# Attention block on eight cores: the opening reordered, loads reissued in another order

## The chip, the cores and the metric

The kernel runs on all 8 cores of one Trainium2 chip (trn2). Its time is the device time of the slowest core, in microseconds (us). Each core has TensorE (PE, matmuls; PEld is its weight load), VectorE (DVE), ScalarE (ACT), GpSimd (POOL) and the queue engine SyncE (SP), which run side by side and wait for one another through semaphores. Cores 0 to 3 lie on one die, 4 to 7 on the other.

## The reference

For each of 4 sequences of 1024 rows of 128 float32 values: the rows are normalised, causal attention with 16 heads of 64 follows, then a gated feed-forward layer of 384 hidden values; each part has a normalisation of its result and a residual.

```python
xn = layernorm(x)                                     # (4, 1024, 128)
q, k, v = xn @ wq[h].T, xn @ wk[h].T, xn @ wv[h].T    # 16 heads of 64
w = softmax(where(causal, q @ k.T / 8, -1e9))
att = concat_h(w @ v) @ wo.T
x = x + layernorm(att)
xn = layernorm(x)
ff = (silu(xn @ wg.T) * (xn @ wu.T)) @ wd.T           # weights: integers / 127
out = x + layernorm(ff)
```

## The kernel before

**Work of one core.** Two cores share a sequence. A core holds all 1024 rows for keys and values (8 tiles of 128) and takes every second row as its own queries: 512, in 4 blocks of 128. Its rows are laid out so that the first 64 of each tile are its own.

**Two parts for every operand.** Matmuls are in float16. So each operand is held as a high part (rounded) and a low part (what rounding left): ScalarE makes the high part from a PSUM bank (line 837), VectorE the low one (`scalar_tensor_tensor`, lines 959 and 962), and a product takes three matmuls (`product3`, lines 530 to 532): high by high, high by low, low by high. Both parts of a head's queries and keys are stacked over 128 partitions in `qs_all` and `ks_all`; the first pair of heads gets them directly (tasks `kd`, `qd`, with doubled weights `w_twice`), the other seven by DMAs on the SP queue (lines 482 to 510). Spare rows of these buffers hold constants of the mask, loaded by `spare(b)` for each of three buffers.

**Tasks.** TensorE's order is the list `ITEMS`: `START`, a regular part, `END`. A task ("misc", kind, u, half) is `x` (transposes of a normalised half of the rows), `k`, `q`, `kd`, `qd` (projections of a pair of heads u), `v` (values of four heads, two tiles in one bank), `m` (row maxima of a head, turned onto one partition by four matmuls with an identity, line 565) or `o` (a pair's output turned). ("s", h, c) is one of five banks of scores of head h for the row maxima (lines 617 and 619), which VectorE reduces (line 980). Banks 2 to 4 hold diagonal tiles and need copies of queries and keys (`copies`, lines 967 and 970). ("st", h, j) is one of five slots of transposed scores (lines 640 to 643), whose exponential (846) and high part (853) ScalarE makes; GpSimd or VectorE makes the low part (1158, 1000). ("pv", h, i) is the product with the values. The maxima of a head must be done before its slots: `m` stands between.

**What sets the order.** All five engines follow orders written out by hand. VectorE's is `START_DVE` and onward, ScalarE's is that of `ITEMS`, GpSimd's is written out at the end of its block. PSUM banks of misc tasks are given by `FIRST_BANKS`; a task waits until its bank's previous content has been read. Three low parts of the opening (`STAGED`) are made by GpSimd, which can't read PSUM: ScalarE makes a second, float32 copy (line 839) and GpSimd subtracts (line 1165).

**Opening.** SP issues x (two halves), the identity, the constants of buffer 0, and the bulk of the key, query and value weights (pairs 1 to 7, 448 KB each, line 463), then two small key tables, the other constants, the output and gate weights and the residual rows. ScalarE issues the three first weight slices. Up to 14 matmuls of zeros warm TensorE (line 734). VectorE takes statistics of both halves of x (917 to 927), GpSimd makes rstd (1119), VectorE normalises eight tiles (941), TensorE transposes them (524). GpSimd scales first weights (1125), makes their low parts (1131), and later splits the slices of pair 1 (1147 to 1151) in the order value, key, query; before the first of these it waits for all three bulk loads. It also masks one key tile for the values (`xv`, 1173 and 1174), which the first value projection waits for. The value projection ("v", 0, 0) stands behind the second score bank of head 0.

## Time and profile before

Three runs took 169.71 us in the median (169.36 to 171.47). The profiled execution took 171.18 us.

| core | 0 | 1 | 2 | 3 | 4 | 5 | 6 | 7 |
|---|---|---|---|---|---|---|---|---|
| span, us | 168.2 | 163.9 | 169.4 | 166.2 | 165.9 | 164.9 | 164.9 | 163.7 |

| core 2, span 169.4 us | PE | PEld | DVE | ACT | POOL |
|---|---|---|---|---|---|
| busy us | 146.4 | 106.6 | 135.1 | 127.3 | 108.6 |
| share | 86% | 63% | 80% | 75% | 64% |

A span runs from the first to the last instruction of a core. Busy shares are means over stages with different limits. PE's busy time is partly modelled, since matmuls are pipelined. In a row of a timeline the bracket tells how long the engine had stood idle and what ended that. The chain of waits follows the work that ended last back to its releasers. The granted clock of TensorE is given as a share of 2.4 GHz: 1.00 is 2.4 GHz, 0.50 is 1.2 GHz.

### The profile page before, as it was taken

The numbers are of one execution on the slowest core, as the hardware profiler recorded it, in microseconds if no ns is written. First come the engines' busy times: TensorE is split into PE (matmuls) and PEld (weight loads), VectorE is DVE, ScalarE is ACT, GpSimd is POOL, SyncE is SP. The second block draws the span as 40 slices with busy tenths as digits, with TensorE's granted clock in tenths as the row PEclk, the third lists the DMA queues.
The fourth block names the chain that finished last, engine by engine and source line by source line (L and its number), as shares of the span: only waits on it lengthen the run. The fifth ranks groups of instructions, "written<-read, shape, count | busy, mean of one in ns | idle before, by whom it ended". The sixth has DMA issues, their size and how long they took to land.

```text
span 169.4 us, 5336 instructions; the slowest of 8 cores (163.7 to 169.4 us)
## 1 busy us (share of the span) xinstructions
PE 146.4 (86%) x1991; PEld 106.6 (63%) x1991; DVE 135.1 (80%) x323; ACT 127.3 (75%) x263; POOL 108.6 (64%) x160
## 2 busy tenths in 40 slices
PE   7579096879899999997999999999999998997940
PEld 2223062635786778686868877786888896863720
DVE  1884419989989989798789979888998865878684
ACT  4036047987799999899799989989998999541730
POOL 1450472959886898699559978967776982015161
PEclk9987959999999999999999999999999999999995
DMA  4999998670940382077009503910950000000002
GB/s 127 208 274 183 201 169 156 169 167 21 230 113 4 80 200 64 4 177 169 0 6 225 119 5 86 232 30 4 226 120 0 4 6 0 6 0 0 4 0 62
DMA packets 13178, 16.31 MB, mean 96 GB/s; under 512 B 1632, under 2 KB 9184, under 8 KB 13152
## 3 DMA queue, kind: packets, MB, share of 16 engines
q1 hardware_dynamic: 12720, 15.77, 41.5%
q8 instruction: 16, 0.26, 0.6%
q10 hardware_dynamic: 432, 0.20, 0.4%
q14 instruction: 10, 0.08, 0.2%
HBM read 5.60 MB, written 0.26 MB: 35 GB/s over the span
## 4 chain that ended last, share of the span: by engine, by line
PE 52%; DVE 15%; DMA 11%; issue 6%; POOL 6%; ACT 5%; SPq 3%; DVEq 0%; POOLq 0%; ACTq 0%
DMA w_raw<-wv 8%; PE st_ps L640 7%; PE st_ps L642 5%; POOL p_lo L1158 4%; PE s_ps L617 4%; PE o_ps L679 4%; PE o_ps L675 4%; PE o_ps L676 4%; DVE part_max L980 4%; PE s_ps L619 3%; PE misc_ps L532 3%; PE misc_ps L530 3%; PE misc_ps L531 3%; DMA ks_all<-k_lo 2%; PE misc_ps L565 2%
## 5 line engine op out<-in xcount | busy, mean ns | idle before, releaser
L1158 POOL TENSOR_TENSOR p_lo<-p_f,p_hi 128x448 f16<-128x448 f32 (+1 forms) x67 | 71.1, 1073 | 20.0 <-ACT p_hi L853 19.3
L980 DVE TENSOR_REDUCE part_max<-s_ps 128x1 f32<-128x512 f32 (+1 forms) x80 | 53.5, 681 | 9.6 <-PE s_ps L619 8.6
L846 ACT ACTIVATE p_f<-st_ps 128x448 f32<-128x448 f32 (+1 forms) x80 | 45.1, 564 | 6.0 <-PE st_ps L643 5.6
L853 ACT CAST p_hi<-p_f 128x448 f16<-128x448 f32 (+1 forms) x80 | 46.5, 584 | 0.0
L640 PE MATMUL st_ps<-qs_all,ks_all 128*128 128x512 f16 (+7 forms) x128 | 32.9, 285 | 0.8 <-ACT p_f L846 0.5
L676 PE MATMUL o_ps<-v_ext,p_hi 128*128 128x64 f16 x300 | 32.9, 193 | 0.0
L675 PE MATMUL o_ps<-v_ext,p_hi 128*128 128x65 f16 x300 | 32.9, 192 | 0.0
L679 PE MATMUL o_ps<-v_ext,p_lo 128*128 128x65 f16 x300 | 29.8, 194 | 0.0
L642 PE MATMUL st_ps<-qs_all,ks_all 65*128 65x448 f16 (+6 forms) x112 | 29.1, 274 | 0.0
L675 PEld LDWEIGHTS o_ps<-v_ext,p_hi 128*128 128x128 f16 x300 | 27.8, 98 | 1.6
L676 PEld LDWEIGHTS o_ps<-v_ext,p_hi 128*128 128x128 f16 x300 | 26.1, 97 | 1.8
L679 PEld LDWEIGHTS o_ps<-v_ext,p_lo 128*128 128x128 f16 x300 | 24.0, 97 | 0.0
L643 PE MATMUL st_ps<-qs_all,ks_all 128*128 128x64 f16 x128 | 23.5, 193 | 0.0
L617 PE MATMUL s_ps<-ks_all,qs_all 128*128 128x512 f16 (+1 forms) x64 | 20.6, 327 | 2.5 <-DVE part_max L980 1.4
L643 PEld LDWEIGHTS st_ps<-qs_all,ks_all 128*128 128x128 f16 x128 | 12.6, 98 | 5.2
L1119 POOL TENSOR_TENSOR rstd<-veps,minus_half 128x2 f32<-128x2 f32 (+1 forms) x8 | 6.4, 795 | 14.5 <-DVE veps L927 14.5
L619 PE MATMUL s_ps<-ks_all,qs_all 128*128 128x128 f16 x128 | 15.1, 221 | 0.5 <-DVE part_max L980 0.5
L640 PEld LDWEIGHTS st_ps<-qs_all,ks_all 128*128 128x128 f16 x128 | 11.9, 98 | 3.3 <-ACT p_f L846 1.0
L619 PEld LDWEIGHTS s_ps<-ks_all,qs_all 128*128 128x128 f16 x128 | 10.3, 99 | 3.0 <-DVE part_max L980 0.9
L962 DVE SCALAR_TENSOR_TENSOR v_ext<-misc_ps,v_ext 128x512 f16<-128x512 f32 x13 | 8.9, 687 | 3.8 <-ACT v_ext L837 3.8
L1147 POOL TENSOR_SCALAR w_raw<-w_raw 128x128 f32<-128x128 f32 x21 | 6.5, 309 | 8.4 <-DMA w_raw<-wv 8.4
L642 PEld LDWEIGHTS st_ps<-qs_all,ks_all 65*128 65x128 f16 x112 | 10.8, 97 | 0.9
(218 smaller groups left out, 341.3 us busy)
## 6 DMA issues: line engine op xcount, KB each, us to landing
ks_all<-k_hi SPq DMA_DIRECT2D x14, 256.0 KB, 3.5
qs_all<-q_hi SPq DMA_DIRECT2D x14, 192.0 KB, 3.4
ks_all<-k_lo SPq DMA_DIRECT2D x14, 128.0 KB, 3.2
qs_all<-aux_q SPq DMA_DIRECT2D x3, 384.0 KB, 10.5
qs_all<-q_hi SPq DMA_DIRECT2D x14, 64.0 KB, 3.5
qs_all<-q_lo SPq DMA_DIRECT2D x14, 64.0 KB, 2.0
ks_all<-aux_k SPq DMA_DIRECT2D x3, 256.0 KB, 14.1
x_sb<-xk SPq DMA_DIRECT2D x2, 256.0 KB, 4.2
```

The source lines that it names most:

```text
L617: last = mm(o[:, 0:full * P], q[:, 0, rows], k[:, 0, t0 * P:(t0 + full) * P], start=True, stop=True)
L619: last = mm(o[:, (t - t0) * P:(t - t0 + 1) * P], q[:, 1 + t % 2, rows], k[:, 1, t * P:(t + 1) * P], start=True, stop=True)
L640: mm(o, k[:, 0, key], q[:, 0, q0:ROWS], start=True, stop=False)
L642: mm(o[:, GROUP:], k[0:HEAD + 1, 1, key], q[0:HEAD + 1, 3, q1:ROWS], start=False, stop=False)
L643: last = mm(o[:, 0:GROUP], k[:, 1, key], q[:, 3, q0:q1], start=False, stop=True)
L675: mm(o, chunk(p_hi, t), value(t)[:, HEAD:2 * HEAD + 1], start=start, stop=False)
L676: mm(o[:, 0:HEAD], chunk(p_hi, t), value(t)[:, 0:HEAD], start=False, stop=False)
L679: return mm(o, chunk(p_lo, t), value(t)[:, HEAD:2 * HEAD + 1], start=False, stop=stop)
L846: nc.scalar.activation(p_f[:, j, 0:SLOT_WIDTH[j]], st_ps[:, (h * NS + j) % 2, 0:SLOT_WIDTH[j]], ACT.Exp).then_inc(exp_done, 1)
L853: nc.scalar.copy(slot_part(p_hi, h, j), p_f[:, j, 0:SLOT_WIDTH[j]]).then_inc(hi_done, 1)
L980: nc.vector.tensor_reduce(part_max[:, h % 2, cols], s_ps[:, n % 2, 0:len(parts) * keys].rearrange("p (i k) -> p i k", k=keys), AX_X, ALU.m ...
L1158: gp.tensor_tensor(slot_part(p_lo, h, j), p_f[:, j, 0:SLOT_WIDTH[j]], slot_part(p_hi, h, j), ALU.subtract).then_inc(lo_done["pool"], 1)
```

## The change

Nothing that is computed changes. What moves:

- **TensorE's order** (`START`): all five score banks of head 0, with the projections of pair 1 between them, stand ahead of the first value projection; the four value projections stand between the slots of head 0. `qd` of head 1 is ahead of the first score bank.
- **VectorE's order** (`START_DVE`): follows it; the copies of queries and keys are items of their own.
- **Staged low parts**: those of head 1's keys and query in place of two value tasks and one key task.
- **GpSimd**: the low part of the key weights and the scaling of the value weights come ahead of the first rstd, the low part of the query weights between the two, the low part of the value weights after the last normalised tile. Pair 1 is split in the order key, query, value, each from a load of its own (64 KB slices, `w_second_in`); the three bulk loads (pairs 2 to 7) are waited for later.
- **SP's order of loads**: slices of pair 1 ahead; bulk weights behind the constants of buffer 1; the constants of buffer 2, the output and gate weights and the residual rows are issued after the stackings of pairs 1, 2 and 3 (`late_loads`).
- **Layout**: x, the residual rows and the output have one contiguous row for each partition, which the host lays out.
- **Warm-up**: 22 matmuls and not 14, and six of 128 columns between the transposes.
- The constants of a buffer are waited for at the third score bank and not at the first.

```diff
@@ -102,7 +102,7 @@
     for n, w in ((7, 1), (10, 0), (6 if u % 2 else 13, 2)):
         POOL_WEIGHTS[divmod(2 * (u - 3) * NS + n, NS)] = (w, u)
 POOL_WEIGHTS = dict(sorted(POOL_WEIGHTS.items()))
-POOL_ORDER = [(2, 1), (1, 1), (0, 1), (1, 2)] + list(POOL_WEIGHTS.values())
+POOL_ORDER = [(1, 1), (0, 1), (2, 1), (1, 2)] + list(POOL_WEIGHTS.values())
 OUTPUT_WEIGHTS = {("st", 2, 2): 0, ("st", 6, 2): 1, ("st", 9, 2): 2, ("st", 12, 2): 3}
@@ -110,7 +110,8 @@
 FIRST_WEIGHTS = [1, 0, 2]
-WARM_UP = 14
+WARM_UP = 22
+WARM_BETWEEN = {(0, 1): 1, (0, 2): 1, (0, 3): 1, (1, 1): 1, (1, 2): 1, (1, 3): 1}
 KEEP_WARM = (23, 4, 1)
 POOL_H = 4
 K_BUFS = 3
@@ -129,21 +130,24 @@
 START = (
     misc_items(("x", 0, 0), ("x", 1, 0), ("kd", 0, 0), ("kd", 0, 1), ("qd", 0, 0), ("kd", 1, 0), ("kd", 1, 1))
-    + [("s", 0, 0), ("s", 0, 1)] + misc_items(("v", 0, 0), ("qd", 1, 0)) + [("s", 0, 2)] + misc_items(("v", 0, 1))
-    + [("s", 0, 3), ("s", 0, 4)] + misc_items(("k", 1, 0), ("m", 0, 0), ("k", 1, 1)) + [("st", 0, 0), ("s", 1, 0)]
-    + [("st", 0, 1), ("s", 1, 1)] + misc_items(("q", 1, 0)) + [("st", 0, 2), ("s", 1, 2)]
-    + [("st", 0, 3), ("s", 1, 3), ("st", 0, 4), ("s", 1, 4)] + misc_items(("v", 0, 2), ("m", 1, 0), ("v", 0, 3))
+    + misc_items(("qd", 1, 0)) + [("s", 0, 0), ("s", 0, 1)] + misc_items(("k", 1, 0)) + [("s", 0, 2)]
+    + misc_items(("k", 1, 1)) + [("s", 0, 3)] + misc_items(("q", 1, 0)) + [("s", 0, 4)] + misc_items(("m", 0, 0))
+    + [("s", 1, 0), ("s", 1, 1), ("st", 0, 0)] + misc_items(("v", 0, 0)) + [("st", 0, 1), ("s", 1, 2)]
+    + misc_items(("v", 0, 1)) + [("st", 0, 2), ("s", 1, 3)] + misc_items(("v", 0, 2)) + [("st", 0, 3), ("s", 1, 4)]
+    + misc_items(("v", 0, 3)) + [("st", 0, 4)] + misc_items(("m", 1, 0))
 )
 START_DVE = (
-    misc_items(("x", 0, 0), ("x", 1, 0), ("kd", 0, 0), ("kd", 0, 1), ("qd", 0, 0)) + [("s", 0, c) for c in range(NM)]
-    + misc_items(("kd", 1, 0), ("kd", 1, 1), ("qd", 1, 0)) + [("s", 1, 0)] + misc_items(("k", 1, 0))
-    + [("s", 1, 1), ("s", 1, 2), ("s", 1, 3), ("s", 1, 4)] + misc_items(("q", 1, 0), ("v", 0, 2), ("v", 0, 3))
-    + misc_items(("v", 0, 0), ("v", 0, 1), ("k", 1, 1), ("m", 0, 0), ("m", 1, 0)) + [("st", 0, j) for j in range(NS)]
+    misc_items(("x", 0, 0), ("x", 1, 0), ("kd", 0, 0), ("kd", 0, 1)) + [("copy_k", 0, 0)] + misc_items(("qd", 0, 0))
+    + [("s", 0, 0), ("copy_q", 0, 0), ("s", 0, 1), ("s", 0, 2), ("s", 0, 3), ("s", 0, 4)]
+    + misc_items(("k", 1, 0), ("k", 1, 1), ("q", 1, 0)) + [("s", 1, 0), ("copy_k", 1, 0), ("copy_q", 1, 0), ("s", 1, 1)]
+    + misc_items(("v", 0, 0)) + [("s", 1, 2)] + misc_items(("v", 0, 1)) + [("s", 1, 3)] + misc_items(("v", 0, 2))
+    + [("s", 1, 4)] + misc_items(("v", 0, 3), ("kd", 1, 0), ("kd", 1, 1), ("qd", 1, 0), ("m", 0, 0), ("m", 1, 0))
+    + [("st", 0, j) for j in range(NS)]
 )
-STAGED = [("v", 0, 0), ("v", 0, 1), ("k", 1, 1)]
-assert sorted(START) == sorted(START_DVE)
+STAGED = [("kd", 1, 0), ("kd", 1, 1), ("qd", 1, 0)]
+assert sorted(START) == sorted(i for i in START_DVE if not i[0].startswith("copy"))
@@ -203,7 +207,7 @@
-FIRST_BANKS = [0, 1, 2, 3, 4, 5, 0, 2, 1, 3, 4, 2, 3, 0, 5, 4, 1]
+FIRST_BANKS = [0, 1, 2, 3, 4, 5, 0, 1, 2, 3, 4, 5, 0, 1, 4, 5, 0]
 BANK = FIRST_BANKS + [n % 2 for n in range(len(FIRST_BANKS), len(MISC) - 1)] + [2]
@@ -431,8 +436,7 @@
         def stage(*task):
-            buf = (out_sb, zn, x1)[STAGED.index(task)].rearrange("p i c -> p (i c)")
-            return buf.rearrange("p (t e) -> p t e", e=HEAD) if task[0] == "v" else buf
+            return (out_sb, zn, x1)[STAGED.index(task)].rearrange("p i c -> p (i c)")
         def first_raw(w):
             raw = w_raw[:, w, 0, :]
@@ -444,9 +448,9 @@
         @block.sync
         def _(sp):
-            xv = xk.rearrange("(t p) d -> p t d", p=P)
             for g in range(2):
-                sp.dma_start(x_sb[:, g * 4:(g + 1) * 4, :], xv[:, g * 4:(g + 1) * 4, :]).then_inc(x_in[g], 16)
+                sp.dma_start(x_sb[:, g * 4:(g + 1) * 4, :].rearrange("p t d -> p (t d)"), xk[:, g * CH:(g + 1) * CH]
+                             ).then_inc(x_in[g], 16)
             sp.dma_start(ident[:, :], ident_in).then_inc(const_in, 16)
             def spare(b):
@@ -458,18 +462,30 @@
                 sp.dma_start(ks_all[HEAD:P, two, 1, :], aux_k.unsqueeze(1).to_broadcast([HEAD, 2, SEQ])
                              ).then_inc(spare_in[b], 16)
+            def second(w):
+                sp.dma_start(w_raw[:, w, 1, :], (wq, wk, wv)[w][:, P:2 * P]).then_inc(w_second_in[w], 16)
+
+            second(1)
+            second(0)
             spare(0)
-            for w in FIRST_WEIGHTS:
-                sp.dma_start(w_raw[:, w, 1:, :].rearrange("p u c -> p (u c)"), (wq, wk, wv)[w][:, P:]).then_inc(w_in[w], 16)
+            second(2)
             sp.dma_start(key_cols_sb[:, :], key_cols).then_inc(key_in, 16)
             sp.dma_start(key_ones_sb[:, :], key_ones).then_inc(key_in, 16)
             spare(1)
-            sp.dma_start(w_raw[:, 3, :, :].rearrange("p u c -> p (u c)"), wo).then_inc(w_in[3], 16)
-            spare(2)
-            for f, src in enumerate((wg, wu, wd)):
-                sp.dma_start(f_int[:, f, :], src).then_inc(f_in, 16)
-            sp.dma_start(xo_sb[:, :, :], xo.rearrange("(i p) d -> p i d", p=P)).then_inc(xo_in, 16)
-
+            for w in FIRST_WEIGHTS:
+                sp.dma_start(w_raw[:, w, 2:, :].rearrange("p u c -> p (u c)"), (wq, wk, wv)[w][:, 2 * P:]
+                             ).then_inc(w_in[w], 16)
+
+            def late_loads(u):
+
+                if u == 1:
+                    spare(2)
+                    sp.dma_start(w_raw[:, 3, :, :].rearrange("p u c -> p (u c)"), wo).then_inc(w_in[3], 16)
+                elif u == 2:
+                    for f, src in enumerate((wg, wu, wd)):
+                        sp.dma_start(f_int[:, f, :], src).then_inc(f_in, 16)
+                elif u == 3:
+                    sp.dma_start(xo_sb[:, :, :].rearrange("p i d -> p (i d)"), xo).then_inc(xo_in, 16)
             for u in range(1, PAIRS):
                 b = u % K_BUFS
@@ -497,22 +513,19 @@
                 keys_high(1)
                 sp.wait_ge(misc_hi, misc_at("q", u, 0) + 1)
                 queries_high(0)
-                if u == 1:
-                    sp.wait_ge(misc_lo, lo_count(misc_at("k", u, 0)))
-                    sp.wait_ge(staged_lo, len(STAGED))
-                else:
-                    sp.wait_ge(misc_lo, lo_count(misc_at("k", u, 1)))
+                sp.wait_ge(misc_lo, lo_count(misc_at("k", u, 1)))
                 keys_low(0)
...
                     sp.dma_start(qs[b][h][0:HEAD, 3, :], q_lo[rows(h), u % 2, :]).then_inc(q_lo_stacked[b][h], 16)
+                late_loads(u)
             for m in range(2):
                 sp.wait_ge(out_ready, m + 1)
-                sp.dma_start(out.rearrange("(i p) d -> p i d", p=P)[:, 2 * m:2 * m + 2, :],
-                             out_sb[:, 2 * m:2 * m + 2, :]).then_inc(out_done, 16)
+                sp.dma_start(out[:, 2 * m * DIM:(2 * m + 2) * DIM],
+                             out_sb[:, 2 * m:2 * m + 2, :].rearrange("p i d -> p (i d)")).then_inc(out_done, 16)
             sp.wait_ge(out_done, 32)
         @block.tensor
@@ -552,6 +565,8 @@
                         pe.wait_ge(const_in, 16)
                     for c in range(4):
                         pe.wait_ge(xn_done, u * 4 + c + 1)
+                        for _ in range(WARM_BETWEEN.get((u, c), 0)):
+                            mm(s_ps[:, 0, 0:P], zeros[:, 0:P], zeros[:, 0:P], start=True, stop=True)
                         last = transposes(bank[:, c * P:(c + 1) * P], [xn[:, u * 4 + c, :]])
                 elif kind == "o":
                     pe.wait_ge(o_done, 2 * u + 2 + half)
@@ -601,18 +616,21 @@
                 b, k, q = (h // 2) % K_BUFS, ks[(h // 2) % K_BUFS][h % 2], qs[(h // 2) % K_BUFS][h % 2]
                 if c == 0:
                     if h < 2:
-                        pe.wait_ge(misc_lo, lo_count(misc_at("qd", h, 0)))
+                        if h:
+                            pe.wait_ge(staged_lo, len(STAGED))
+                        else:
+                            pe.wait_ge(misc_lo, lo_count(misc_at("qd", 0, 0)))
                     else:
                         pe.wait_ge(k_stacked[b][h % 2], stackings(h // 2) * 32)
                         pe.wait_ge(q_stacked[b][h % 2], stackings(h // 2) * 32)
-                    if h < 2 * K_BUFS:
-                        pe.wait_ge(spare_in[b], 32)
                 for i, t0, tiles, at in MAX_BANKS[c][0]:
...
                         pe.wait_ge(copies_made, 2 * (h + 1))
+                    if h < 2 * K_BUFS and c == FIRST_DIAGONAL:
+                        pe.wait_ge(spare_in[b], 32)
                     if full > 0:
                         last = mm(o[:, 0:full * P], q[:, 0, rows], k[:, 0, t0 * P:(t0 + full) * P], start=True, stop=True)
                     for t in range(t0 + max(full, 0), t0 + tiles):
@@ -836,7 +851,9 @@
                 (hi, _), scale = misc_dst(kind, u, half)
                 nc.scalar.activation(hi, misc_src(n, kind), ACT.Copy, scale=scale).then_inc(misc_hi, 1)
                 if (kind, u, half) in STAGED:
-                    nc.scalar.activation(stage(kind, u, half), misc_src(n, kind), ACT.Copy, scale=scale).then_inc(staged, 1)
+                    rows = slice(HEAD, P) if kind == "kd" else slice(0, HEAD)
+                    nc.scalar.activation(stage(kind, u, half)[rows, :], misc_src(n, kind)[rows, :], ACT.Copy,
+                                         scale=scale).then_inc(staged, 1)
             def exp(h, j):
@@ -962,11 +979,16 @@
                 stt(out=lo, in0=misc_src(n, kind), scalar=scale, in1=hi, op0=ALU.mult,
                     op1=ALU.subtract).then_inc(misc_lo, 1)
-            def copies(h):
-
+            def copy_q(h):
+
+                dve.wait_ge(misc_hi, misc_at("qd", h, 0) + 1)
                 nc.vector.tensor_copy(qs[0][h][0:HEAD, 1:3, :],
                                       qs[0][h][0:HEAD, 0, :].unsqueeze(1).to_broadcast([HEAD, 2, ROWS])
                                       ).then_inc(copies_made, 1)
+
+            def copy_k(h):
+
+                dve.wait_ge(misc_hi, misc_at("kd", h, 1) + 1)
                 nc.vector.tensor_copy(ks[0][h][0:HEAD, 1, :], ks[0][h][0:HEAD, 0, :]).then_inc(copies_made, 1)
             def row_max(h, c):
@@ -1020,8 +1042,10 @@
                     misc(*item[1:])
                 elif item[0] == "s":
                     row_max(*item[1:])
-                    if item[1] < 2 and item[2] == 0:
-                        copies(item[1])
+                elif item[0] == "copy_k":
+                    copy_k(item[1])
+                elif item[0] == "copy_q":
+                    copy_q(item[1])
                 elif item[0] in ("st", "end"):
                     if 2 <= n < LAST * NS + 2:
@@ -1133,12 +1157,14 @@
             scale_first(1)
             scale_first(0)
+            low_first(1)
+            scale_first(2)
             pool.wait_ge(const_made, 1)
             make_rstd(0, 4)
+            low_first(0)
             make_rstd(1, 4)
-            scale_first(2)
-            for w in FIRST_WEIGHTS:
-                low_first(w)
+            pool.wait_ge(xn_done, TILES)
+            low_first(2)
             def weights(w, u):
@@ -1159,27 +1185,32 @@
                                      ALU.subtract).then_inc(lo_done["pool"], 1)
             def staged_low(*task):
-                i = STAGED.index(task)
-                pool.wait_ge(staged, i + 1)
+                kind, u, half = task
+                pool.wait_ge(staged, STAGED.index(task) + 1)
                 hi, lo = misc_dst(*task)[0]
-                gp.tensor_tensor(lo, stage(*task), hi, ALU.subtract).then_inc(staged_lo, 1)
-
-            for w in FIRST_WEIGHTS:
-                pool.wait_ge(w_in[w], 16)
-            weights(2, 1)
-
+                rows = slice(HEAD, P) if kind == "kd" else slice(0, HEAD)
+                gp.tensor_tensor(lo, stage(*task)[rows, :], hi[rows, :], ALU.subtract).then_inc(staged_lo, 1)
+
+            def second_weights(w):
+                pool.wait_ge(w_second_in[w], 16)
+                weights(w, 1)
+
+            second_weights(1)
+            second_weights(0)
+            pool.wait_ge(const_in, 16)
+            gp.tensor_copy(ident16[:, :], ident[:, :]).then_inc(ident16_made, 1)
+            pool.wait_ge(ident16_made, 1)
+            for task in STAGED:
+                staged_low(*task)
+            pool.wait_ge(staged_lo, len(STAGED))
+            second_weights(2)
             pool.wait_ge(key_in, 32)
...
             gp.tensor_copy(v_ext[:, :, :, 2 * HEAD].rearrange("p b t -> p (b t)"), key_ones_sb[:, :]).then_inc(ones_made, 1)
-            weights(1, 1)
-            weights(0, 1)
-            pool.wait_ge(const_in, 16)
-            gp.tensor_copy(ident16[:, :], ident[:, :]).then_inc(ident16_made, 1)
-            staged_low("v", 0, 0)
-            staged_low("v", 0, 1)
-            staged_low("k", 1, 1)
+            for w in FIRST_WEIGHTS:
+                pool.wait_ge(w_in[w], 16)
             weights(1, 2)
             pending = None
             for item in ITEMS:
...
+    def by_partition(a):
+        return lay(a.reshape(-1, P, DIM).transpose(1, 0, 2).reshape(P, -1))
...
-        maps.append(dict(shared, xk=lay(x[seq][order]), xo=lay(x[seq][own]),
+        maps.append(dict(shared, xk=by_partition(x[seq][order]), xo=by_partition(x[seq][own]),
...
```

## Rows read from the trace of the kernel before

**Rows 1.** Cores: span from first to last instruction, mean granted clock.

```profile
core 2: 169.4 us, clock 0.967
core 5: 164.9 us, clock 0.966
core 7: 163.7 us, clock 0.982
```

**Rows 2.** Chain of waits, core 2: start, length in us, what.

```profile
4.85 14.02 DMA w_raw<-wv
22.04 0.43 PE misc_ps L530
```

**Rows 3.** Timeline of core 2: start, length, engine, line, operation [idle before, releaser].

```profile
16.65 0.60 PE L617 MATMUL s_ps<-ks_all,qs_all 128*128 128x512 f16 x2
19.04 0.30 POOL L1147 TENSOR_SCALAR w_raw<-w_raw 128x128 f32<-128x128 f32 x1 [8.38 <-DMA w_raw<-wv]
21.12 0.27 PE L530 MATMUL st_ps<-w_hi,xv_hi 128*128 128x256 f16 x1 [3.86 <-POOL xv_lo L1174]
35.13 0.38 PE L565 MATMUL o_ps<-ident,neg_max 128*128 128x128 f16 x4 [0.64 <-DVE neg_max L992]
36.27 0.38 PE L640 MATMUL st_ps<-qs_all,ks_all 128*128 128x512 f16 x1
```

**Rows 4.** Timeline of core 7, the same columns.

```profile
15.32 0.30 POOL L1147 TENSOR_SCALAR w_raw<-w_raw 128x128 f32<-128x128 f32 x1 [4.78 <-DMA w_raw<-wv]
16.40 0.61 PE L617 MATMUL s_ps<-ks_all,qs_all 128*128 128x512 f16 x2
30.06 0.38 PE L565 MATMUL o_ps<-ident,neg_max 128*128 128x128 f16 x4 [0.65 <-DVE neg_max L992]
31.20 0.38 PE L640 MATMUL st_ps<-qs_all,ks_all 128*128 128x512 f16 x1
```

**Rows 5.** Timeline of core 5.

```profile
17.78 0.59 PE L617 MATMUL s_ps<-ks_all,qs_all 128*128 128x512 f16 x2
31.25 0.38 PE L565 MATMUL o_ps<-ident,neg_max 128*128 128x128 f16 x4 [0.64 <-DVE neg_max L992]
32.39 0.38 PE L640 MATMUL st_ps<-qs_all,ks_all 128*128 128x512 f16 x1
```

**Rows 6.** Stretch of core 7: length, engines busy, clock, DMA share, GB/s.

```profile
16.40:30.06 13.66, 10.21 (x82) 6.11 (x82) 12.41 (x25) 10.70 (x21) 10.70 (x22) 1.00 0.90 202
```

**Rows 7.** Timeline of core 2, normalising; last row: durations min/median/max ns.

```profile
5.95 1.02 POOL L1119 TENSOR_TENSOR rstd<-veps,minus_half 128x4 f32<-128x4 f32 x1 [0.98 <-DVE veps L927]
8.98 1.29 POOL L1131 TENSOR_TENSOR w_twice_lo<-w_raw,w_twice_hi 128x256 f16<-128x256 f32 x2
7.53 3.22 DVE L941 TENSOR_SCALAR xn<-x_sb,mv,rstd 128x128 f32<-128x128 f32 x8
L941 DVE TENSOR_SCALAR xn<-x_sb,mv,rstd x2: 696/702/707, 9.0 to 9.7; 128x128 f32<-128x128 f32 x2
```

**Rows 8.** Stretches of core 2, columns as rows 6.

```profile
2.00:6.00 4.00, 4.00 (x13) 1.43 (x11) 1.42 (x9) 2.30 (x4) 0.65 (x3) 1.00 0.86 226
6.00:10.00 4.00, 1.60 (x7) 0.83 (x6) 3.67 (x16) 0.80 (x2) 3.27 (x5) 1.00 0.95 210
11.00:13.00 2.00, 1.64 (x5) 0.54 (x5) 1.04 (x2) 0.63 (x2) 0.00 (x0) 0.61 0.95 328
```

**Rows 9.** DMA issues of core 2: destination, queue, count, KB, median us to landing.

```profile
w_raw<-wv ACTq DMA_DIRECT2D x1, 64.0 KB, 4.6
ks_all<-aux_k SPq DMA_DIRECT2D x1, 256.0 KB, 7.9
w_raw<-wo SPq DMA_DIRECT2D x1, 512.0 KB, 16.5
```

**Rows 10.** Groups of instructions: POOL of core 2, DVE of core 7.

```profile
L1165 POOL TENSOR_TENSOR v_ext<-out_sb,v_ext 128x512 f16<-128x512 f32 x1 | 1.1, 1118 | 0.0
L959 DVE SCALAR_TENSOR_TENSOR ks_all<-y_ps,ks_all 64x512 f16<-64x512 f32 x1 | 0.7, 694 | 0.0
```

10 lines of the change are left out of this document (4 added, 6 removed).

## The prediction

> **What bounds the kernel now.** The spans of the cores come first, because the time is that of the slowest one [rows 1]: core 2 takes 169.4 us, core 5 164.9, core 7 163.7. They do equal work, so the question is where 5.7 us open up between cores 2 and 7. The chain of waits of core 2 answers: its longest piece by far is the load of the value weights, 14.02 us, up to 18.87 [rows 2]. In the order of time [rows 3], TensorE issues the first two score banks of head 0 at 16.65 (call this moment T), and then stands still until 21.12, since its next item is the value projection, which needs GpSimd's split of pair 1 of those weights (that starts at 19.04) and the two masked key blocks. Core 7 got the same load at 15.32 and hardly stops [rows 4]. From T to the matmuls that turn the row maxima of head 1 ("m1") the two need 18.48 us (16.65 to 35.13) and 13.66 us (16.40 to 30.06); core 5, whose load also came in time, needs 13.47 [rows 5].
>
> After m1 the cores agree. The first scores for the exponentials of head 1 ("st1") come 1.14 us after m1 on all three, and from st1 to the end of the span are 133.1 us (169.4 - 36.27), 132.5 (163.7 - 31.20) and 132.5 (164.9 - 32.39). So span = T + (T to m1) + 1.1 + 132.5 to 133.1, and what the opening loses or gains comes out of the end unchanged. In the 13.66 us of core 7 VectorE is busy for 12.41 [rows 6]: without the wait, the opening is bound by VectorE.
>
> **Part 1: scores ahead of value projections.** Items are reordered, and the three low parts that ScalarE stages and GpSimd makes are now those of head 1's operands, not those of two value blocks and a key block. The wait of core 2 goes, and the stretch is then as on cores 7 and 5, but for what VectorE does in it: before m1 it now makes six low parts (second pair's keys and queries, three value blocks) where it made four, 2 x 0.65 = 1.3 us more at the step of back-to-back ones (each 0.69, [rows 10]), and one copy of 0.4 less, which is ahead of T. The 0.9 fits into the 1.25 us that core 7 left idle (13.66 - 12.41). I take 13.6 from T to m1: 4.9 us less on core 2, nothing on core 7. After m1 VectorE is 1.3 us better off; the first maxima of head 2 come in a stretch where it is the bound, but only until other engines bind, so I credit 0.3 and bound it by 0 and 1.3. Late next would be the same value weights: GpSimd now splits them behind two other splits, the small identity and three staged low parts of 1.12 us each [rows 10]. From the end of the normalisation, E (10.75 on core 2, [rows 7]), I count 0.4 for the last first-pair low part, two splits at 1.1, 0.3, then the staged ones. These are tied to ScalarE, which makes a high part and a staged copy (0.6 each) for each of three: done near T + 3.5, hence split and masked blocks by T + 5.4. TensorE wants them about T + 6.6: 5.0 from T to m0 (three projections of three matmuls at 0.22 between five banks, VectorE's five maxima and its scalings behind them), then m0, two banks and the first scores. Cost nothing, with 1.2 us of cover; without it each microsecond late is one on the path.
>
> **Part 2: T.** On core 2 T = E + 5.90. Between lie fifteen matmuls of 512 columns, nine of which make the first bank's operands, at a granted clock that averages 0.61 in 11 to 13 us, 1.2 GHz for most of it and 2.4 for the rest [rows 8]; at 1.2 GHz one takes 0.43 us [rows 2], at 2.4 GHz half of it, 0.22. The change puts 8 more warm-up matmuls ahead (1.7 us at 0.22, 3.4 at 0.43) and six small ones between transposes. From 6 to 10 us TensorE was busy for 1.60 of 4.00 us [rows 8], the transposes included, so the eight lie in idle time; where the first 14 ran wholly at 0.43 (to 7.2) the eight end near 9.0, which costs at most 0.3, since the last normalised block paces the transposes. If the clock holds, the path key 0, key 1, query (matmuls, ScalarE 0.6, VectorE 0.68 each) gives T = E + 5.0. But the three projections of head 1 (nine matmuls, 2.0 us at 0.22; the three for its queries are newly ahead of the banks) then end at E + 5.0 too, and at 1.2 GHz at E + 6.5 to 7.3. Before the clock fell TensorE had been busy for 40% (those 1.60 us); the eight lift it to 80%, the six fillers (0.05 each) hardly count, and the transposes stay paced by VectorE until E. So I take a part of the stretch at 1.2 GHz: T = E + 5.8.
>
> **Part 3: E.** Normalising took 3.22 us for eight blocks of 0.34: the last ones took 0.70 each beside GpSimd's low parts of 0.65 [rows 7]. (The Trainium skill, SBUF — State Buffer, section "SBUF: two separate sides", says VectorE and GpSimd share a port pair that the first takes for its whole instruction; the 0.70, which is 0.34 and a wait, agrees.) Moving the low parts frees about 1 us, but one, 0.65, now stands between the two rstd calculations of about 1.02, and the scaling of the value weights ahead of the first, behind a load that landed at 6.25 (issued 1.65, 4.6 later [rows 9]), 0.3 after the first rstd began (5.95). So with R the end of the first rstd (6.97 on core 2): E was R + 3.78 and becomes R + 0.65 + 1.04 + 4 x 0.34 = R + 3.1, with R 0 to 0.7 later. Contiguous rows of x: 226 GB/s arrived while x in 512-byte pieces was in flight, 328 when longer pieces were [rows 8], so x and the three small loads beside it could land up to 1 us sooner than the 6.1 of x's second half; bounds 0 and 1.0. (The Trainium skill, DMA: Bandwidth & Descriptors, "Specifications", puts line rate at 512 B and up: by that, contiguous rows bring nothing and E is 0.4 later than I take.) Since 226 and 328 differ I take 0.4 sooner. On core 2: 6.97 + 0.35 (half of the 0.7) + 3.1 - 0.4 = 10.0. The slowest core is later: T was 16.65 on core 2, 16.40 on core 7 and 17.78 on core 5, so I add 0.8: E = 10.8, bounds 10.1 and 11.5.
>
> **Part 4: loads.** The two early weight slices are issued by 3.3 us with little ahead; wanted after E. The constants of the first buffer landed 7.9 after issue, at 11.0 [rows 9]; issued 1 us later, they are wanted only at T + 1.7, cover 6 us. Value slice and key columns lie ahead of the bulk: wanted near T + 3.5. The bulk of three weights has as many bytes ahead of it as the output weights had, which landed at 25.9 (9.4 + 16.5) [rows 9]: bound above; nothing of the kernel's second half waits behind it any more, so about 21. GpSimd waits for all three before any low part of the probabilities, which ScalarE's second exponential pass needs near T + 14.4 = 31: cover 2.9 us even at 25.9 (1.1 split, 1.1 low part). Output weights, third constants, gate weights and residual move behind the stackings of pairs 1, 2, 3: 3, 3 and 1 issues of some 0.65 us on SP, which then waits for the next pair's keys anyway (two or more heads' work away); they are first used from head 2 on, with over 15 us of cover, which I take as nothing. The rows of the output: at most 0.2 us at the end, taken as 0.
>
> **Sum.** T = 10.8 + 5.8 = 16.6; m1 + 13.6 = 30.2; st1 + 1.1 = 31.3; to the end 133.0 less the 0.3 credited, = 164.0. The profiled execution took 171.18 with a span of 169.4, so 1.8 around it: **165.8 us**. It stood 0.9% above the median of 169.71; a change of 2% (3.4 us), about what a measurement of this kernel can tell from no change, begins at 166.3.
> With the bounds (E 10.1 to 11.5, T - E 5.0 to 6.5, after m1 0.3 either side) span is 162.2 to 165.7, time 164.0 to 167.5; that is the forecast's own range. Chance 0.68, about 7 in 10 of it below 166.3.
>
> **Rivals.**
> Clock stays at 1.2 GHz through all projections, as on core 5, where T was 17.78 [rows 5] in spite of 14 warm-ups. With one projection more ahead, 0.65 to 1.3 at 0.43 a matmul: T 18.4 to 18.9, span 166.0, time 167.8. For it: six small fillers; against: eight full matmuls. 0.12.
> GpSimd is late with value weights by 1 to 2 us beyond its cover, and each of them is on the path: 166.8 to 167.8, in the middle 167.3. For it: its queue got six more instructions ahead of the value weights. 0.07.
> The gain is lost or was never there for the median: another core or a later wait sets the end; 169 to 170. Against it: three cores whose remainder is equal within 0.6 us. 0.08.
> Slower: the bulk weights, now last on the SP queue, hold all of GpSimd's probability low parts. If L is their landing, st1's exponentials wait from L = 28.8 on, and each later microsecond is one of time; slower than before from L = 32.7, by 2% (173.1) from L = 36.1. From there it is worked by (L - 28.8) + 165.8; for L = 37, 174. Against it: 25.9 for the same bytes. 0.05.
>
> Range 164.0 to 169.0: it leaves out the slower case, most of the no-gain case, and little at the fast end. Faster 0.50 (0.48 of the forecast, 0.02 of the rest), same 0.45, slower 0.05.
>
> **What would show it.** Right: no idle of TensorE over 1 us between T and m1 ended by GpSimd; m1 at 29 to 31.5 on every core; T to m1 13 to 14; cores within 2 us of each other; the normalising instructions at 0.34. Wrong: granted clock 0.5 beyond 15 us; rstd 1 ending after 9.5; a wait for the bulk weights followed by one of ScalarE; st1 to the end other than 132 to 133.5.

## The result, and the profile after

The changed kernel takes 168.06 us, the median of 20 runs (165.91 to 169.28); the kernel before, run beside it, takes 169.7 (168.52 to 171.53, 20 runs). The ratio is 0.988, 95% interval 0.985 to 0.991: 1.2% faster, and the same by a measure of 2%. Ratios leave out runs in which one die lags or the time is over 1.5% above the fastest; 15 of these 20 are left. The forecast was 165.8 in a range of 164.0 to 169.0. The range held the time; the gain, 1.2% of 169.7 or 2.1 us, is about half of the 3.9 us forecast. The profiled execution took 168.38 us.

Cores of the kernel after (span from first to last instruction, mean granted clock), the counterpart of [rows 1]:

```profile
core 1: 164.4 us, clock 0.989
core 4: 166.6 us, clock 0.968
core 5: 162.8 us, clock 0.980
```

The cores lie 3.8 us apart, where 5.7 us were before. Timeline of core 4, kernel after (start, length, engine, line, operation, [idle before, what ended it]):

```profile
7.63 0.30 POOL L1149 TENSOR_SCALAR w_raw<-w_raw 128x128 f32<-128x128 f32 x1 [3.13 <-DMA w_raw<-wq]
8.53 0.30 POOL L1149 TENSOR_SCALAR w_raw<-w_raw 128x128 f32<-128x128 f32 x1
8.80 1.02 POOL L1143 TENSOR_TENSOR rstd<-veps,minus_half 128x4 f32<-128x4 f32 x1
10.41 1.01 POOL L1143 TENSOR_TENSOR rstd<-veps,minus_half 128x4 f32<-128x4 f32 x1
11.46 1.11 DVE L958 TENSOR_SCALAR xn<-x_sb,mv,rstd 128x128 f32<-128x128 f32 x4 [0.15 <-POOL rstd L1143]
18.60 0.60 PE L635 MATMUL s_ps<-ks_all,qs_all 128*128 128x512 f16 x2
31.47 0.38 PE L580 MATMUL misc_ps<-ident,neg_max 128*128 128x128 f16 x4 [0.99 <-DVE neg_max L1014]
32.61 0.38 PE L658 MATMUL st_ps<-qs_all,ks_all 128*128 128x512 f16 x1 [0.76 <-ACT qs_all L847]
```

The four points of the sum can be read off: E (end of the normalisation) = 12.57 (11.46 + 1.11), T (first two score banks) = 18.60, m1 (head 1's maxima turned) = 31.47, st1 (head 1's first scores for the exponentials) = 32.61. The 3.86 us that TensorE waited for GpSimd in [rows 3] are gone, and T to m1 takes 12.87 us where [rows 3] gave 18.48. On all eight cores it is 12.87 to 13.05; before it was 13.2 to 18.5. What has come in its place stands first in the chain of waits of core 4 (start, length, what):

```profile
1.17 6.40 DMA w_raw<-wq
9.79 0.67 POOL w_twice_lo L1155
10.46 0.98 POOL rstd L1143
55.85 4.10 DMA ks_all<-k_lo
71.25 4.33 DMA ks_all<-k_lo
```

The chain begins with the query slice's load, and GpSimd's reciprocal deviations follow it. By the terms of the forecast, core 4:

```
                       forecast   measured   difference
E                        10.8       12.57      +1.8
E to T                    5.8        6.03      +0.2
T to m1                  13.6       12.87      -0.7
m1 to st1                 1.1        1.14       0.0
st1 to the end          132.7      133.99      +1.3
span                    164.0      166.6       +2.6
```

So two terms missed, one ahead of the repaired stretch and one long behind it, and the experiments took these apart.

**The clock behind m1.** Stretches of core 4, then of core 1, kernel after (busy time of TensorE, its weight loads, VectorE, ScalarE, GpSimd with counts; granted clock; DMA share; GB/s):

```profile
29.47:32.47 3.00, 1.39 (x16) 1.00 (x13) 2.98 (x8) 2.94 (x7) 2.24 (x5) 1.00 0.67 165
32.47:36.47 4.00, 3.86 (x16) 1.71 (x17) 1.58 (x3) 1.82 (x4) 2.64 (x5) 0.57 0.84 225
```

```profile
27.98:30.98 3.00, 1.39 (x16) 1.00 (x14) 2.98 (x8) 2.93 (x7) 2.25 (x5) 1.00 0.55 120
30.98:34.98 4.00, 3.85 (x35) 2.40 (x36) 2.80 (x5) 3.17 (x7) 2.81 (x5) 1.00 1.02 264
```

The same 3 us around m1 on core 7 of the kernel before:

```profile
28.06:31.06 3.00, 2.35 (x27) 1.74 (x24) 3.00 (x8) 2.59 (x6) 2.85 (x6) 1.00 0.64 146
```

In the 3 us around m1 TensorE is busy for 1.39 us; the two waits of 0.99 and 0.76 seen above fall into them. In the kernel before it was busy for 2.35 us there, with one wait of 0.65. Behind m1 the clock falls to 1.2 GHz on core 4: 16 matmuls in 4 us where core 1, at 2.4 GHz, gets through 35. In this execution it fell behind m1 on seven of eight cores; before, on none. The step from head 1's maxima to head 2's takes 8.44 to 8.97 us on these seven and 7.29 on core 1; before it took 7.82 or 8.48. Part of what the fall costs comes back in the third step: from head 1's maxima to head 4's the seven need 22.5 to 23.1 us and core 1 21.6, so it costs 0.9 to 1.5 us.

Seven of eight is one execution, and more than is usual. Of the 120 cores in the 15 executions behind the ratio, 49 have a mean clock over the span of 0.985 or more (162.9 us on average), 30 one near 0.98 (163.9) and 41 one of 0.974 or less (165.5). The slowest core of the execution has 0.978 or less in 14 of the 15.

**Pair 5's keys.** From head 8's maxima to head 9's the eight cores needed 6.90 us before and 7.60 to 8.08 after. TensorE waits there for the low half of pair 5's keys, which lands 4.1 to 4.6 us after its issue, before 3.1 to 3.4. TensorE's wait and the load on core 4 of the kernel after, then the load on core 4 of the kernel before:

```profile
91.21 0.38 PE L635 MATMUL s_ps<-ks_all,qs_all 128*128 128x512 f16 x1 [0.67 <-DVE part_max L1002]
ks_all<-k_lo SPq DMA_DIRECT2D x1, 128.0 KB, 4.3
```

```profile
ks_all<-k_lo SPq DMA_DIRECT2D x1, 128.0 KB, 3.4
```

The bracket names VectorE, but the load, issued at 86.85, lands at 91.12, just ahead of the matmul at 91.21. Pair 6's keys show the same on five cores, core 4 among them: they land in 4.1 to 4.5 us there and in 3.1 to 3.2 on the other three, and the step from head 10's maxima to head 11's takes 7.56 to 8.02 us against 6.90; it took 6.97 to 7.15 before. In the 1 us from 88 to 89, while the load of pair 5 is in flight, core 4's queues show (packets, MB, share of 16 engines):

```profile
q1 hardware_dynamic: 193, 0.22, 104.2%
q8 instruction: 1, 0.02, 7.9%
```

One packet of instructions, 7.9% of 16 engine-microseconds, is 1.3 us of one DMA engine. If the load is complete only when each of its DMA engines has done its part, that one can hold it up; experiment 5 tests this.

### The profile page after: what moved, and what is told of

Same layout as the page of the kernel before. It is cut to its first block, busy times and chain, and to the rows that moved or that the text cites. A ratio compares the mean times of both kernels' runs of the same rounds, so it can differ in the third digit from the quotient of the medians.

```text
span 166.6 us, 5368 instructions; the slowest of 8 cores (162.8 to 166.6 us)
## 1 busy us (share of the span) xinstructions
PE 147.5 (89%) x2005; PEld 107.9 (65%) x2005; DVE 133.9 (80%) x323; ACT 127.7 (77%) x263; POOL 109.1 (65%) x160
## 4 chain that ended last, share of the span: by engine, by line
PE 38%; DVE 15%; POOL 14%; ACT 11%; DMA 9%; issue 8%; SPq 2%; ACTq 0%; DVEq 0%; POOLq 0%
POOL p_lo L1184 9%; DMA ks_all<-k_lo 5%; PE st_ps L658 5%; DMA w_raw<-wq 4%; PE s_ps L635 4%; ACT p_hi L870 4%; PE st_ps L660 3%; DVE part_max L1002 3%; PE o_ps L694 3%; PE o_ps L690 3%; DVE v_ext L979 3%; PE o_ps L691 3%; ACT p_f L863 3%; PE misc_ps L537 2%; PE misc_ps L580 2%
## 5 line engine op out<-in xcount | busy, mean ns | idle before, releaser
L1184 POOL TENSOR_TENSOR p_lo<-p_f,p_hi 128x448 f16<-128x448 f32 (+1 forms) x67 | 71.5, 1079 | 23.2 <-ACT p_hi L870 22.5
L979 DVE SCALAR_TENSOR_TENSOR v_ext<-misc_ps,v_ext 128x512 f16<-128x512 f32 x14 | 9.6, 686 | 3.1 <-ACT v_ext L852 3.1
L979 DVE SCALAR_TENSOR_TENSOR k_lo<-misc_ps,k_hi 128x512 f16<-128x512 f32 x12 | 8.2, 686 | 3.5 <-ACT k_hi L852 3.5
```

Of the source, the lines that this page charges most:

```text
L1184: gp.tensor_tensor(slot_part(p_lo, h, j), p_f[:, j, 0:SLOT_WIDTH[j]], slot_part(p_hi, h, j), ALU.subtract).then_inc(lo_done["pool"], 1)
```

## The experiments

Each ran beside the kernel before; all ratios are to it. "Step 1" is from head 1's maxima to head 2's, "step 8" from head 8's to head 9's, "rest" from st1 to the end; means or ranges over the eight cores of the profiled execution. The ratios of 1, 3, 5 and 6 rest on 5 to 10 runs of the version, those of the others on 3 to 6; the columns to the right of them come from one execution each.

```
kernel             ratio   interval        E mean/max    T-E mean  step 1        step 8      rest mean
before              -                      10.96/11.52    6.07    7.82 to 8.48  6.90        132.6
after              0.988  0.985 to 0.991   11.04/12.57    5.80    7.29 to 8.97  7.60-8.08   133.9
1 short rows       0.990  0.985 to 0.994   10.66/11.50    5.57    7.27 to 9.13  7.63-8.31   132.9
2 rstd first       0.989  0.980 to 0.999   10.83/11.99    5.75    7.27 to 8.87  7.63-8.57   133.2
3 early loads      1.003  0.997 to 1.009   11.41/12.56    5.76    7.28 to 13.5  7.62-7.92   135.4
4 warm-up 14       0.988  0.980 to 0.996   11.06/12.00    6.23    8.50 to 9.11  6.90-6.96   133.0
5 warm-up 14+14    0.993  0.990 to 0.996   11.54/12.16    6.42    7.27 to 8.86  7.46-8.37   133.3
6 loads alone      1.004  1.000 to 1.008   10.91/11.86    6.27    7.82 to 8.48  6.90        135.2
7 fillers at m1    0.976  0.969 to 0.984   11.04/11.61    5.68    7.24 to 7.26  7.46-7.96   132.3
8 rstd free, 22    0.979  0.972 to 0.987    9.85/10.33    5.38    7.28 to 9.00  7.51-8.26   133.1
9 rstd free, 14    0.979  0.974 to 0.985   10.06/10.39    5.96    7.28 to 8.97  6.90-6.99   133.2
10 8 + fillers     0.969  0.963 to 0.974   10.07/10.82    5.74    7.24 to 7.26  7.51-7.95   132.0
11 9 + fillers     0.972  0.966 to 0.978    9.97/10.50    6.07    7.24 to 7.25  7.58-7.93   132.4
12 10, warm-up 26  0.973  0.968 to 0.978   10.06/11.05    5.37    7.24 to 7.26  7.52-8.49   132.2
```

**1. Short rows of x again.**

```diff
-sp.dma_start(x_sb[:, g * 4:(g + 1) * 4, :].rearrange("p t d -> p (t d)"), xk[:, g * CH:(g + 1) * CH]
+sp.dma_start(x_sb[:, g * 4:(g + 1) * 4, :], xk.rearrange("(t p) d -> p t d", p=P)[:, g * 4:(g + 1) * 4, :]
```

> The changed kernel with x and the residual rows loaded in 512-byte pieces again; all else as changed. Compared with the changed kernel, core by core. Theory 1 (long pieces of x on the SP queue hold back the small weight slices on the ScalarE queue, which GpSimd now waits for ahead of the first rstd): the scaling of the query weights starts at 4.3 to 5.3 us as before the change (5.3 to 7.6 with long rows), the first rstd ends 0.3 to 0.8 sooner, E on the slowest core under 11.5 (12.57). Rival: the slices are late because two more slices follow them on SP: nothing changes, E 10.4 to 12.6. Theory 2, for the part after st1 (133.1 to 134.8 us, 132.0 to 133.2 before the change): the low keys of pair 5 land 4.1 to 4.6 us after issue where it was 3.1 to 3.4, because the queue has moved another number of pieces by then; with the old pieces it is 3.1 to 3.4 again and st1 to the end shrinks by 0.7 to 1.0. Rival: late loads or cores in step cause it, and it stays 4.1 to 4.6. Time: 0.99 of before by the rival, 0.98 by both theories.

DMA issues of core 4 (destination, queue, KB, us from issue to landing), this kernel and then the kernel after:

```profile
w_raw<-wq ACTq DMA_DIRECT2D x1, 64.0 KB, 3.6
w_raw<-wv ACTq DMA_DIRECT2D x1, 64.0 KB, 4.9
```

```profile
w_raw<-wq ACTq DMA_DIRECT2D x1, 64.0 KB, 6.4
w_raw<-wv ACTq DMA_DIRECT2D x1, 64.0 KB, 6.6
```

With 2 KB pieces of x on SP's queue the small query slice on ScalarE's comes late: GpSimd scales it at 6.0 us on average (up to 7.63), against 4.7 with 512-byte pieces and 4.9 before. The second half of x lands at 5.71 on average against 6.06, and VectorE begins on it at 5.92 against 6.15. So the long pieces gain 0.2 to 0.4 for x and cost 1.3 for the slice, which GpSimd here needs ahead of its first deviation. (The Trainium skill, DMA: Bandwidth & Descriptors, section "Queues, rings and completion order", says each engine takes turns between queues by the packet; by that, larger packets on one side take a larger share, and the two landings agree.) E's maximum falls from 12.57 to 11.50, yet the time stays the same within the interval: the pieces explain the late slice and not the whole loss. Another wait is behind it: with the query slice early, GpSimd stands idle for the value slice on all eight cores (0.1 to 2.2 us), and its first deviation ends 1.4 us behind that landing, at 7.88 on average against 8.28 in the kernel after and 7.24 before. The pieces have nothing to do with pair 5's keys, which landed as late as in the kernel after (4.1 to 4.9 us).

**2. GpSimd's deviations in the order of before.** All low parts, and the value slice's scale, go behind both calculations.

```diff
-low_first(1)
-scale_first(2)
...
 make_rstd(0, 4)
-low_first(0)
 make_rstd(1, 4)
-pool.wait_ge(xn_done, TILES)
-low_first(2)
+scale_first(2)
+for w in FIRST_WEIGHTS:
+    low_first(w)
```

> The changed kernel with GpSimd's first instructions in the order of before: both scalings, both rstd, value scaling, then three low parts. Theory (the waits for the value slice and the low part between the rstd cost more than undisturbed normalising gives): first rstd ends 6.7 to 7.7 on all cores but one whose x or query slice is late, the second 8.0 to 9.0 (9.3 to 11.4 now), normalising takes 3.2 us from then on again with blocks of 0.70, E 10.0 to 11.0, so 0.3 to 0.8 sooner than changed. Rival (the forecast's: moved low parts gain 0.7): E 0.3 to 0.7 later than changed. Time 0.985 by the first, 0.99 by the second.

The first deviation ends at 7.60 on average, 0.7 sooner than in the kernel after; what is left against 7.24 before is the wait for the query slice. But E's mean is 10.83 against 11.04, and its maximum 11.99, where 10.0 to 11.0 was expected. From the second deviation's end to E it takes 2.0 to 2.1 us again (after: 1.15), so what the undisturbed normalisation gains is about what the low part between the deviations costs. That part of the change is nearly even; the wait for the query slice, which both orders have, is not.

**3. The late loads back in the opening.** The slices of pair 1 stay ahead and the bulk weights stay behind the constants of buffer 1.

```diff
-late_loads(u)
...
+spare(2)
+sp.dma_start(w_raw[:, 3, :, :].rearrange("p u c -> p (u c)"), wo).then_inc(w_in[3], 16)
+for f, src in enumerate((wg, wu, wd)):
+    sp.dma_start(f_int[:, f, :], src).then_inc(f_in, 16)
...
```

> The changed kernel with the third constants, output weights, gate weights and residual rows issued in the opening again, behind the bulk weights. If late issue is what lengthens the part after st1: st1 to the end 132.0 to 133.2 as before the change. If it is not (number of pieces, or cores in step): 133.1 to 134.8 as changed. The opening (E, T, T to m1 12.9 to 13.1) does not change by either, since these loads stand last in the queue; should they be what held up the value weights before, T to m1 would lengthen by up to 1 us. Time 0.985 to 0.99.

Chain of waits, core 0 of this kernel:

```profile
22.45 12.26 DMA ks_all<-k_lo
```

Pair 1's keys are stacked at 22.45, where the kernel before did it at 32.1 on the same core; they now wait 12.3 us behind the weights, step 1 is 11.3 to 13.5 us on five cores, and all of the gain is lost (1.003). Neither expectation held: the rest is 132.1 to 138.8 us. Moving the computation forward is worth nothing while these loads stand in the opening.

**6. The loads alone.** The kernel before with the new order of loads and nothing else.

```diff
+for w in (2, 1, 0):
+    sp.dma_start(w_raw[:, w, 1, :], (wq, wk, wv)[w][:, P:2 * P]).then_inc(w_second_in[w], 16)
...
+for w in FIRST_WEIGHTS:
+    sp.dma_start(w_raw[:, w, 2:, :].rearrange("p u c -> p (u c)"), (wq, wk, wv)[w][:, 2 * P:]
...
+late_loads(u)
```

> The kernel before with the changed kernel's order of loads alone: the second slices of the value, key and query weights one by one, the rest of them behind the constants, the output and feed-forward weights and the own rows behind the stackings of pairs 1 to 3; x in its short rows, the projections, GpSimd's and VectorE's work in the order of the kernel before. Theory 1, the scattered waits between the first score bank and head 1's maxima (13.2 to 18.5 us before, 12.9 to 13.05 us changed) come from the weights and stackings queued behind the large loads: then this stretch is 12.9 to 14.0 us on every core and the whole 0.983 to 0.992 of the time before. Theory 2, they come from the order of the computation, the value projections ahead of head 0's score banks and GpSimd's work that they wait for: then two cores or more still show over 15 us, and the ratio is 0.993 to 1.003.

T to m1 is 13.05 us on every core, as in the changed kernel: for that stretch the order of loads alone suffices, and the reordering ahead of it adds nothing. The time is still 1.004, outside both expectations, for head 4's first scores: the step from head 2's maxima to head 3's takes 9.1 us on average against 6.5. TensorE of core 4, and the busy tenths of the DMA engines from 36 to 46 us, this kernel:

```profile
46.20 0.38 PE L627 MATMUL s_ps<-ks_all,qs_all 128*128 128x512 f16 x1 [2.88 <-DMA ks_all<-k_lo]
DMA  6959659979999989998999999999999999999999
```

and the same tenths of the kernel after:

```profile
DMA  0000000000000497988999579999989983825969
```

Pair 1's stacking is issued at 28 us here and at 25 on the same core of the kernel after. The loads queued behind it end before pair 2's stacking there (the row of zeros) and run into it here: pair 2's keys land 5.0 to 7.9 us after issue on the eight cores, against 3.5 to 4.6. So the parts need each other: new order of loads without the earlier scores (1.004), earlier scores with the late loads put back (1.003), both (0.988).

**4. 14 warm-ups, none between the transposes.**

```diff
-WARM_UP = 22
-WARM_BETWEEN = {(0, 1): 1, (0, 2): 1, (0, 3): 1, (1, 1): 1, (1, 2): 1, (1, 3): 1}
+WARM_UP = 14
+WARM_BETWEEN = {}
```

> The changed kernel with 14 warm-up matmuls and none between the transposes. If the extra ones hold the clock: T - E is 5.2 on three cores of the changed kernel and 6.0 to 6.3 on five; without them it is 6.0 to 7.3 on all, as projections run at a granted clock of 0.50 for longer, and the slowest core loses 0.5 to 1.0: time 0.993. Rival (they do nothing, the clock depends on when the stretch falls): T - E 5.2 to 6.3 again, time 0.988.

T - E is 5.7 to 6.7 us, so the extra warm-ups do help there. But the time is 0.988 as with them, and not the 0.993 expected: step 8 is 0.9 us shorter, which experiment 5 takes up.

**5. The same, and 14 matmuls of 8 columns behind the warm-up.**

```diff
+for _ in range(14):
+    mm(s_ps[:, 0, 0:8], zeros[:, 0:P], zeros[:, 0:8], start=True, stop=True)
```

> The changed kernel with the warm-up back at 14 matmuls of 512 columns and none between the first projections, and 14 matmuls of 8 columns behind the warm-up: TensorE's program has as many instructions as in the changed kernel, but the opening's clock is warmed no more than before. It asks why the low half of pair 5's keys lands 4.1 to 4.6 us after its issue in the changed kernel and 3.1 to 3.5 us in the kernel before and with 14 warm-ups. Theory 1: TensorE's instructions are fetched through the same DMA engines in large pieces, and which pair's stacking meets a fetch is set by the number of instructions ahead of it. Then the first half lands 4.1 to 4.6 us after its issue again, the step from the maxima of head 8 to those of head 9 is 7.6 to 8.1 us, and the time from the first 512-column matmul behind head 1's maxima to the end is 133.0 to 134.8 us. Theory 2: it is the instant at which the opening ends, or its clock, that shifts the meeting. Then the landing stays at 3.1 to 3.5 us, the step at 6.90 us and the rest at 132.5 to 133.3 us, as with 14 warm-ups alone.

Without the 14 matmuls (experiment 4) step 8 is 6.90 to 6.96 on all eight cores and the keys land in 3.1 to 3.5 us; with 14 tiny ones back, which did not shorten T - E (6.42 on average against 6.23), it is 7.46 to 8.37 and they land in 4.0 to 4.9. Seven matmuls more in another place do the same (experiment 11 against 9: 7.58 to 7.93 against 6.90 to 6.99). So the number of instructions ahead decides this step. The warm-ups buy 0.4 us of T - E (5.80 against 6.23) and lose 0.9 here: the two kernels tie.

That a packet of instructions holds up the keys is inferred from its place in time; it was not moved by itself. The 14 traces agree: on the 32 cores of the kernel before and of experiments 4, 6 and 9 the keys landed within 3.6 us, and the packet began 2.2 us or more behind their issue, or there was none; on the 80 others they took 4.0 to 5.1 us, and it began 0.8 to 2.5 us behind. The count is not all: in experiment 9, with TensorE's program of experiment 4, step 8 is short again, but pair 4's keys land in 4.6 to 4.8 us on six cores, and there the step from head 6's maxima to head 7's takes 8.1 to 8.4 us (7.4 to 7.7 in experiment 4). What moved the delay there is not shown.

**7. Fillers in the waits around m1.**

```diff
 elif kind == "m":
+    for _ in range(4 if u == 1 else 0):
+        mm(bank[:, :], zeros[:, 0:P], zeros[:, :], start=True, stop=True)
     pe.wait_ge(neg_max_made, u + 1)
...
+for _ in range(3 if n == NS else 0):
+    mm(st_ps[:, n % 2, 0:ROWS], zeros[:, 0:P], zeros[:, :], start=True, stop=True)
 if j == 0:
     pe.wait_ge(misc_hi, misc_at("m", h, 0) + 1)
```

> The changed kernel with seven matmuls of 512 columns of zeros in TensorE's two waits at the end of the opening: four ahead of the turning matmuls of head 1's maxima, where it stands idle for 1.0 us, and three between these and the first scores of head 1, where it stands for 0.76 us. In the changed kernel the granted clock falls to 0.50 for 3.5 to 4 us some 2 us behind these waits on seven of eight cores, and the step from the maxima of head 1 to those of head 2 takes 8.4 to 9.0 us; on core 1 the clock stays at 1.00 and the step takes 7.29. Theory 1, the two waits let the clock fall: with them filled it stays at 1.00 on every core, the step is 7.3 to 7.5 us on all eight, the rest behind the first scores is shorter by 1.0 to 1.5 us on seven of them (132.3 to 133.5 us), and the time falls by about 1 us against the changed kernel, to 166.5 to 167.3 us. Theory 2, the clock falls for another reason (what the chip as a whole draws, or the stretch ahead of the waits): then half of the cores or more still show 0.50 and 8.4 us or more.

TensorE of core 4 and its stretches (columns as before):

```profile
28.34 1.02 PE L577 MATMUL misc_ps<-zeros 128*128 128x512 f16 x4
29.41 0.40 PE L582 MATMUL misc_ps<-ident,neg_max 128*128 128x128 f16 x4
29.64 0.81 PE L651 MATMUL st_ps<-zeros 128*128 128x512 f16 x3
27.41:30.41 3.00, 2.95 (x24) 1.58 (x21) 3.00 (x8) 2.98 (x7) 2.25 (x5) 1.00 0.48 115
30.41:34.41 4.00, 3.94 (x37) 2.42 (x36) 2.90 (x6) 3.24 (x8) 2.94 (x5) 1.00 0.93 231
```

The waits are full (2.95 of 3.00 us), the clock stays at 2.4 GHz, and step 1 is 7.24 to 7.26 us on all eight cores, here and in the three later kernels with the same seven fillers: 32 of 32. Without them it fell on 7 of 8, 8 of 8 and 3 of 8 cores (after, 4, 1), and on 4, 4, 4 and 7 of 8 in experiments 2, 5, 8 and 9. The rest falls from 133.9 to 132.3 us, of which 1.0 is in the first three steps and 0.3 in that from head 10's maxima to head 11's, which the clock does not explain. The ratio falls from 0.988 to 0.976, with intervals that do not meet; it rests on three runs, and the medians of the two kernels over the runs of the ratio, 167.79 and 166.69 us, lie closer (0.7%), since the kernel before took 170.84 us beside this one and 169.7 beside the other. (The Trainium skill, TensorE: Matmul & The Clock Gate, section "Part 1: The HAM clock gate (the "warmup" mystery)", says that an idle array is throttled to half its clock and activity releases it; the trace agrees in so far as the filled stretch kept 2.4 GHz, but the stretch ahead of the fall was busy for 1.39 of its 3 us.) Core 1 of the kernel after kept its clock with the same 1.39 us, so the idle makes the fall possible and does not fix it.

**8 and 9. GpSimd free ahead of the first deviation.** Scale and low part of the key slice, first deviation, scale of the query slice, second deviation; the rest behind the normalisation; short rows; 22 warm-ups, or 14 and none between.

```diff
+pool.wait_ge(const_made, 1)
 scale_first(1)
-scale_first(0)
 low_first(1)
-scale_first(2)
-pool.wait_ge(const_made, 1)
 make_rstd(0, 4)
-low_first(0)
+scale_first(0)
 make_rstd(1, 4)
 pool.wait_ge(xn_done, TILES)
-low_first(2)
+low_first(0)
+scale_first(2)
...
 second_weights(0)
 pool.wait_ge(const_in, 16)
+low_first(2)
```

> A version of the changed kernel in which nothing that waits for a load but the key slice stands ahead of GpSimd's first reciprocal deviation: scale and low part of the key slice, the four of the first half, scale of the query slice, the four of the second half, and behind the normalisation the query slice's low part and the value slice's scale; ScalarE makes the value slice's high part behind the first key part, and GpSimd its low part ahead of the 16-bit unit matrix. x and the own rows in 512-byte pieces. Theory 1, the end of the normalisation is late where GpSimd waits for the query and value slices: it then comes 0.5 to 1.2 us earlier than in the changed kernel (9.6 to 11.2 us on the cores, against 10.4 to 12.6), the first score bank 0.3 to 1.0 us earlier, and the whole is 165.5 to 167.0 us, 0.975 to 0.987 of the time before. Theory 2, the query part's low half is needed so early, or the value slice so soon, that what is won in front is lost to the first score bank or to the stackings: the stretch from the end of the normalisation to the first score bank grows by 0.5 us or more, and the ratio stays at 0.987 to 0.992.

> The same version with 14 warm-ups and none between the first projections. If the extra warm-ups only shorten the stretch from the end of the normalisation to the first score bank by about 0.4 us and cost about 0.7 us in pair 5's stacking, this one is 0.2 to 0.8 us shorter than with 22: the step from head 8's to head 9's maxima is 6.90 us, the rest behind head 1's maxima 132.3 to 133.3 us. If the landing of pair 5's keys hangs on more than the number of warm-ups, the two come within 0.3 us of each other.

GpSimd, core 4, the version with 22:

```profile
6.46 1.02 POOL L1149 TENSOR_TENSOR rstd<-veps,minus_half 128x4 f32<-128x4 f32 x1 [0.74 <-DVE veps L950]
7.46 0.30 POOL L1155 TENSOR_SCALAR w_raw<-w_raw 128x128 f32<-128x128 f32 x1
7.87 1.02 POOL L1149 TENSOR_TENSOR rstd<-veps,minus_half 128x4 f32<-128x4 f32 x1
10.12 0.67 POOL L1161 TENSOR_TENSOR w_twice_lo<-w_raw,w_twice_hi 128x256 f16<-128x256 f32 x1 [1.23 <-DVE xn L964]
```

The first deviation now waits for VectorE alone and ends at 7.48, where it ended at 9.82. E comes 1.2 us sooner on average (9.85) and 2.2 on the slowest core. Against experiment 1, which has the short rows too, it is 0.8, and this is what GpSimd's order gives by itself. E to T does not grow: nothing asked for the late items. The versions tie at 0.979. One wins 0.6 us of T - E, the other step 8.

**10, 11 and 12. The same with the fillers; then 26 warm-ups for 22.**

> The version whose GpSimd waits for the key slice alone ahead of its first reciprocal deviation (22 warm-ups, short rows) with the same seven fillers. On four cores of that version the clock fell and the step was 8.6 to 9.0 us, on the other four 7.28. If the waits cause it, all eight show 7.3 to 7.5 us, the slowest core comes 1.0 to 1.6 us sooner, and the ratio to the kernel before is 0.967 to 0.976 against 0.979. If the fillers shift the instruction fetches into other stackings, one of the later steps is 0.4 to 0.8 us longer on several cores and the gain is halved.

> The same with 14 warm-ups. Its clock fell on most cores. With the fillers the first step is 7.3 to 7.5 us on all; seven more matmuls than the version without them, so the fetch may reach pair 5's stacking again (step from head 8's maxima 7.5 to 8.0 us against 6.90). Ratio to the kernel before 0.967 to 0.976, within 0.4% of the version with 22.

> The best version so far (GpSimd waits for the key slice alone ahead of its first reciprocal deviation, short rows, seven fillers around head 1's maxima) with 26 warm-ups for 22. In it four cores stood idle for about 1 us between the last warm-up (ending at 7.6) and the first transpose (8.6), their granted clock fell to 0.50 from 11 to 14 us and the first score bank came 6.2 to 6.3 us behind the end of the normalisation; the other four had the clock at 1.00 and needed 5.2. Theory 1, the idle behind the warm-up lets the clock fall: four more, 0.86 us at 0.22 each, fill it, at least seven cores need 5.2 to 5.5 us, and the slowest core comes 0.6 to 1.0 us sooner: ratio to the kernel before 0.961 to 0.967 against 0.969. Theory 2, the clock falls for the transposes' own gaps, or the four delay the first transposes by as much as they save: then three cores or more still need 6 us and the ratio stays at 0.967 to 0.973.

Core 4 with 22 warm-ups, then with 26:

```profile
7.00:9.00 2.00, 0.99 (x6) 0.39 (x4) 1.93 (x13) 0.40 (x1) 0.92 (x2) 1.00 1.03 217
11.00:14.60 3.60, 3.34 (x8) 1.15 (x9) 1.50 (x3) 1.92 (x4) 3.12 (x10) 0.53 1.04 208
```

```profile
7.00:9.00 2.00, 2.00 (x15) 1.19 (x12) 1.80 (x10) 0.40 (x1) 1.62 (x3) 1.00 1.00 209
11.00:14.60 3.60, 3.41 (x17) 1.39 (x16) 2.69 (x5) 2.70 (x6) 2.48 (x8) 1.00 1.07 197
```

Idle of 1.0 us between warm-up and transposes, and the clock is low through the projections; filled, it holds. Seven of eight cores need 5.21 to 5.31 us from E to T, with 22 only four. On the eighth, core 3, the clock held too, but the 26 warm-ups ran until about 9.8 us (8.5 on core 0), the first transpose began only at 9.68, and E to T took 6.26. The time did not follow: 0.973 against 0.969, within each other's intervals, with medians of 164.67 and 164.83 us over those runs. Core 1, the slowest with 26 (162.5 us), got the first half of x at 5.9 us and the second at 6.8, the others at 3.7 to 4.7 and 5.3 to 6.6, so its E was 11.05; why its loads were late is open. With 14 warm-ups (11) the fillers bring step 1 to 7.25 on all cores too, but step 8 from 6.9 to between 7.6 and 7.9, as the expectation named. The lowest ratio is that of 10, 3.1% faster than the kernel before and 1.9% than the change; 11 and 12 cannot be told from it.

## Why the prediction was right or wrong

**Right: what bound the kernel, and Part 1.** The gap between the cores came from the queued value weights, and it closed. T to m1 was put at 13.6 and measured 12.9 to 13.05, 0.7 too high: VectorE was busy for 12.20 us in it where 12.41 plus 0.9 had been counted. It does make the six low parts ahead of m1, but head 0's last negation takes 0.17 us where it held VectorE for 0.85, and the three copies that both kernels make behind T take 0.3 us less between them. The cover of the value weights held, by 0.6 us instead of 1.2: the masked blocks were done at 24.4 (T + 5.8), the value projection began at 24.98 without a wait. The bulk weights, put at about 21 us, had landed by 17.7 to 19.9. But which part brings the shorter stretch was wrong: experiment 6 has the same 13.05 without the reordering. What the reordering brings, by the landings of experiment 6, is pair 1's stacking early enough that the late loads are through before pair 2's.

**Missed: Part 3, E on the slowest core.** The step that failed is "R 0 to 0.7 later". R, the end of the first deviation, came 1.0 us later on average (8.28 against 7.24) and 2.4 on core 4 (9.82 against 7.44). On core 4 the query slice landed at 7.56, and its scaling, the key slice's low part, the value slice's scaling and the deviation itself followed without a gap. The forecast considers the value slice, by its landing under short pieces of x, and the query slice not at all. The key slice's low part ahead of the first deviation was not counted; with the query slice scaled at 4.7, as on core 2 before, it would have ended ahead of the value slice's landing. The contiguous rows, counted as 0.4 sooner for x (VectorE began on the second half 0.4 sooner, 5.92 against 6.34 on average), held back both slices. From R to E 3.1 was forecast; 2.75 came. By the rule of the Trainium skill named beside it (DMA: Bandwidth & Descriptors, "Specifications") the rows would bring nothing; against short rows in the same kernel they brought x 0.2 to 0.4 us, and cost more.

**Mis-sized: Part 2.** 5.8 forecast, 6.03 on core 4; 5.2 on the three cores whose clock held, 6.0 to 6.3 on five. The partial fall was the right picture.

**Missed: "to the end 133.0 less the 0.3".** The remainder was taken as unchanged by the opening. VectorE's relief of 0.3 is there where the clock holds: on core 1 the first three steps make 21.6 us (7.29, 6.45, 7.87) against 21.9 on core 5 before. On seven cores the fall of the clock cost 0.9 to 1.5 over these three steps, pair 5's keys cost all eight 0.7 to 1.2, and pair 6's cost five of them 0.5 to 0.9. On core 4 the remainder was 1.3 us more than forecast. Neither was among the rivals: the forecast considers the clock up to T only, and the count of instructions nowhere.

Of the signs named for "right", three came: no idle of TensorE ended by GpSimd between T and m1, normalising instructions of 0.34 us in the median, and T to m1 of 12.87 to 13.05 us, at the lower edge of 13 to 14. m1 lay at 28.6 to 31.5, on two cores a little below the 29 named; cores within 2 us of each other and 132 to 133.5 us behind st1 did not come. Of the signs for "wrong", three came, all on core 4: a first deviation that ends after 9.5 us, a granted clock of 0.5 beyond 15 us (until 15.8, and again behind m1), and more than 133.5 us behind st1.

None of the four rivals happened: 168.06 lies outside the forecast's own range (up to 167.5) and inside the wider one. That the wider range held it is luck. It was widened for rivals that did not come, and the time got there by two faults that add up, the late E and the longer remainder, less 0.7 for a third that goes the other way.

**Open:** why x lands later on one core than on the others, differently in each execution; whether and how one packet of instructions holds up a load; what decides on which cores the clock falls.

## What to carry to other kernels

When a wait that has covered TensorE's idle times goes, look at the granted clock behind each remaining wait, tens of microseconds further on, and try fillers where two waits lie close together. Here they lengthened neither wait (T to m1 12.86 us on average against 12.95, m1 to st1 1.10 against 1.14), but with 14 warm-ups the seven more instructions brought step 8 from 6.9 to 7.7 us: look at the loads far behind too. Ask of each reordering which load every moved instruction now waits for, and of each longer DMA piece which small load on another queue it passes. Loads and the computation that makes room for them are one change: with the new order of loads alone, and with the late loads put back, nothing of the gain was left (1.004 and 1.003).

## What the runs showed of the hardware that was not expected

Fourteen matmuls of 8 columns in the first 10 us made a load issued some 75 us later take 1 us longer (4.0 to 4.9 us against 3.1 to 3.5), and step 8 grow from 6.9 to 7.5 us or more. Behind two waits of 0.99 and 0.76 us the clock fell to 1.2 GHz on seven cores of eight in one execution, where behind one of 0.65 it fell on none. A 64 KB load on one queue took 4.8 us on average beside 2 KB pieces on another and 3.5 beside 512-byte ones; on core 4, 6.4 and 3.6.
